# First routing and first experts of a two-layer attention and mixture-of-experts kernel joined in one block, with the first experts' weights loaded during the scatters

## The chip, the cores and the metric

One core of one Trainium2 chip. The metric is the device time of one launch in microseconds (us), lower is better. A time is the median of several runs; a profile is one execution.

## The reference

What is computed, per layer, on x of 4 batches x 512 tokens x 256 features (all float32):

```python
x = x + L0_xattn(layernorm(x), ctx)      # 16 heads of 16, output product and bias
x = x + L0_ffn(layernorm(x))             # 64 experts, top 4, room for 256 tokens each
x = x + L1_xattn(layernorm(x), ctx)      # 16 heads of 64
x = x + L1_ffn(layernorm(x))             # 8 experts, top 1, and a dense branch
```

The part that the change touches is the feed-forward network of layer 0:

```python
logits = x @ router_w                                  # 2048 x 64
top_p, top_i = top_k(softmax(logits), 4)
buf[expert_id, pos] = x[token_idx]                     # 64 experts x 256 rows x 256
h1 = einsum('ech,ehf->ecf', buf, w1)                   # w1: 64 x 256 x 256
g = silu(h1[..., :128]) * h1[..., 128:]
y = einsum('eci,eih->ech', g, w2)                      # w2: 64 x 128 x 256
out[token_idx] += y[expert_id, pos] * prob
```

## The kernel before, in words

The kernel is written by hand for the five engines, stage by stage. A stage is a function that allocates its SBUF tiles, PSUM banks and semaphores and opens one `nc.Block()`, in which every engine has its own program. Within a block engines wait for each other by semaphores that the code names; at the end of a block all engines meet (each runs a drain, GpSimd gathers them and lets them go), and the next stage begins. The order of the work of an engine is the order in which its program is written. Six stages follow each other in `build` (L1859 on): projections, masked attention of layer 0, routing of layer 0, experts of layer 0, attention of layer 1, tail.

**`route0_stage`** (L732) goes over the four batches b. TensorE turns the attention's output (`turn_o`) and multiplies it by the output weights (`product`), VectorE adds it to x (`add`), normalizes it (`norm`), picks the four best experts (`pick`) and works out the slot of every token (`place`, whose last instruction is L644). SyncE's program (L756) saves each sum to memory (L761) and at its end waits for these saves. GpSimd's program (L769) waits for `placed` of batch b and issues 16 indirect DMAs (L773), each of which scatters 128 rows of the normalized x (`xn[b]`) to the slots of `scratch_xe`; they add to the semaphores `scattered0` and `scattered1`, and GpSimd waits for both before the block ends. VectorE's `place(b)` waits for the scatters of batch b - 2. In between TensorE makes keys and values for layer 1 (`KeyValue.make`, L681, 46 pieces), ScalarE copies each out of PSUM (L718) and saves it (L710), with four buffers: a copy waits for the save of four pieces before.

**`experts0_stage`** (L931) goes over the 64 experts, four at a time (`DEEP` = 4, `BODIES` = 16). For expert e SyncE loads 256 rows of `scratch_xe` (L956) and the weights `w1` (L958) and `w2` (L959) into buffer e % 4; TensorE turns the rows (`turn`, L972), VectorE copies them out of PSUM (L1056), TensorE multiplies by `w1` (`first`, L983), ScalarE takes the silu (L1024), VectorE the product with the gate (L1062), TensorE multiplies by `w2` (`second`, L992), ScalarE copies the result and stores it (L1030, L1032). SyncE's loop runs over all 16 bodies:

```python
with sp.Fori(0, BODIES) as body:
    for i in range(DEEP):
        e = body * DEEP + i
        sp.wait_ge(s["turned"], e + 1)
        sp.dma_start(rows[i][:, :, :], at(x_in, e)).then_inc(s_rows[i], 16)
        sp.wait_ge(s["y"], e + 1)
        sp.dma_start(w1[i][:, :, :], ...).then_inc(s_w[i], 16)
        sp.dma_start(w2[i][:, :], ...).then_inc(s_w[i], 16)
```

TensorE adds `DEEP` to `turned` and `y` when its program of the stage begins, so SyncE's first four experts find their waits met from then on. The tiles of the routing are given up before those of the experts are allocated.

Of the kernel before, what the change touches and what calls it, by code (L numbers as in the profile page):

```python
# [5 lines left out]
P = 128  # L6
B, S, D = 4, 512, 256
# [30 lines left out]
class Store:  # L38


    def __init__(self, nc, ctx, prefix):
        self.nc, self.ctx, self.prefix = nc, ctx, prefix
# [4 lines left out]
    def ps(self, name, shape=(P, 512), dt=F32):  # L47
        return self.ctx.enter_context(self.nc.psum_tensor(f"{self.prefix}_ps_{name}", list(shape), dt))
# [683 lines left out]
def route0_stage(nc, c, io, d):  # L732

    R = NT * TOP0
    with ExitStack() as ctx:
        st = Store(nc, ctx, "r0")
        s = st.sems("o_turned oT_out x_in2 x_in3 product summed normed turned xT_out logits maxed exped picked counted placed "
                    "scattered0 scattered1 x_saved0 x_saved1")
        wo, wr, bo = c["wo0"], c["wr0"], c["bo0"]
        oT, x4 = st.sb("oT", [P, KD, S]), [c["x_first"][i] for i in range(2)]  # L740
        x1, xn = [st.sb(f"x1{i}", [P, NT, D]) for i in range(2)], [st.sb(f"xn{i}", [P, NT, D]) for i in range(B)]
        xT = st.sb("xT", [P, KD, S])
        nb = norm_buffers(st)
        r = Router(nc, st, c, E0, TOP0, CAP0)
        slot_write = [st.sb(f"slot_write{i}", [P, R], U32) for i in range(2)]
        ps_y = [st.ps(f"y{i}") for i in range(2)]
        ps_x = [st.ps(f"x{i}") for i in range(KD)]
        ps_l, ps_p = st.ps("l"), st.ps("p")
        kv = KeyValue(nc, st, c, d, 0, KV_EARLY, [st.ps(f"k{i}") for i in range(2)],
                      [st.sb(f"kv{i}", [P, S])[:, :] for i in range(4)])  # L750
        logits = ps_l[:, 0:NT * E0].rearrange("p (t e) -> p t e", t=NT)
        s_x, s_scattered = (s["x_saved0"], s["x_saved1"]), (s["scattered0"], s["scattered1"])

        with nc.Block() as block:
            @block.sync
            def _(sp):  # L756
                def leave_sum(b):
                    sp.wait_ge(s["summed"], b + 1)
                    if b + 2 < B:
                        sp.dma_start(x4[b % 2], io["x"][b + 2].rearrange("(t p) f -> p t f", p=P)).then_inc(s[f"x_in{b + 2}"], 16)  # L760
# [1163 lines left out]
```

## Time and profile before

| | us |
|---|---|
| three runs | 1468.82, 1471.08, 1471.26 |
| median | 1471.08 |
| profiled execution, whole time | 1470.88 |
| its span in the profile | 1468.9 |
| TensorE (PE) busy | 1385.1, 94% of the span |
| VectorE (DVE) busy | 777.2, 53% |
| ScalarE (ACT) busy | 657.4, 45% |
| GpSimd (POOL) busy | 549.8, 37% |
| mean granted TensorE clock | 0.976 of full |

Times within the profile count from the span's start. PE is TensorE's matmuls, PEld its weight loads, which run beside them; a float32 matmul can show as more records than the code has calls. SPq, ACTq, POOLq and so on are the sequencers of the engines: DMA issues, waits, branches and drains stand there and do not count as busy. The routing of layer 0 runs from about 328 to 450, its experts from about 456 to 677.

### The profile page before, as it was taken

The numbers are of one execution on the slowest core, as the hardware profiler recorded it, in microseconds if no ns is written. First come the engines' busy times: TensorE is split into PE (matmuls) and PEld (weight loads), VectorE is DVE, ScalarE is ACT, GpSimd is POOL, SyncE is SP. The second block draws the span as 40 slices with busy tenths as digits, with TensorE's granted clock in tenths as the row PEclk, the third lists the DMA queues.
The fourth block names the chain that finished last, engine by engine and source line by source line (L and its number), as shares of the span: only waits on it lengthen the run. The fifth ranks groups of instructions, "written<-read, shape, count | busy, mean of one in ns | idle before, by whom it ended". The sixth has DMA issues, their size and how long they took to land. (4 is left out here: it accounts for less than half of the span.)

```text
span 1468.9 us, 23084 instructions
## 1 busy us (share of the span) xinstructions
PE 1385.1 (94%) x7248; PEld 914.2 (62%) x7248; DVE 777.2 (53%) x2162; ACT 657.4 (45%) x1443; POOL 549.8 (37%) x719
## 2 busy tenths in 40 slices
PE   7779999989995999998899999999999999999997
PEld 4456666757663777776444444444544677667886
DVE  7557777756821333332577677677656386521111
ACT  3446666653331232332466666666666203332221
POOL 0177878750771000003355645634434101223111
PEclk9989999999996999999999999999999999999999
DMA  7786464503664898987723211210010342112450
GB/s 254 229 235 198 149 203 157 180 16 116 236 235 162 281 285 280 285 282 254 248 62 104 65 56 67 79 58 29 30 58 1 58 173 72 40 38 84 148 166 25
DMA packets 176501, 209.31 MB, mean 142 GB/s; under 512 B 25285, under 2 KB 149993, under 8 KB 176400
## 3 DMA queue, kind: packets, MB, share of 16 engines
q1 hardware_dynamic: 141328, 153.93, 33.2%
q10 hardware_dynamic: 26624, 33.56, 6.3%
q0 software_dynamic: 8448, 20.55, 4.2%
q8 instruction: 53, 0.87, 0.3%
q14 instruction: 48, 0.39, 0.1%
HBM read 125.57 MB, written 84.97 MB: 143 GB/s over the span
## 5 line engine op out<-in xcount | busy, mean ns | idle before, releaser
L1219 POOL TENSOR_SCALAR a_prob<-a_prob,a_recip 128x512 f32<-128x512 f32 x256 | 174.9, 695 | 210.5 <-DVE a_recip L1352 210.0
L1420 ACT ACTIVATE a_prob<-a_ps_s,a_nmax 128x512 f32<-128x512 f32 x256 | 174.2, 686 | 89.5 <-DVE a_nmax L1347 79.5
L565 ACT ACTIVATE a_pT<-a_ps_t 128x512 f32<-128x512 f32 x256 | 150.3, 601 | 101.3 <-PE a_ps_t L505 91.9
L485 POOL TENSOR_SCALAR a_low<-a_low,a_nmax 128x512 f32<-128x512 f32 x256 | 174.1, 697 | 56.4 <-DVE a_nmax L542 56.2
L1347 DVE TENSOR_REDUCE a_nmax<-a_ps_s 128x1 f32<-128x512 f32 x256 | 163.8, 682 | 49.3 <-PE a_ps_s L1265 49.0
L1274 PEld LDWEIGHTS a_ps_t<-c_ident,a_prob 128*128 128x128 f32 x1024 | 109.9, 141 | 103.9 <-issue 62.4
L505 PE MATMUL a_ps_t<-c_ident,a_low 128*128 128x128 f32 x1024 | 155.3, 274 | 1.6 <-POOL a_low L485 1.6
L505 PEld LDWEIGHTS a_ps_t<-c_ident,a_low 128*128 128x128 f32 x1024 | 129.1, 142 | 25.7 <-POOL a_low L485 4.1
L1274 PE MATMUL a_ps_t<-c_ident,a_prob 128*128 128x128 f32 x1024 | 140.8, 280 | 3.8 <-POOL a_prob L1219 3.4
L1056 DVE COPY e_xT<-e_ps_x 128x512 f32<-128x512 f32 x64 | 44.3, 692 | 185.2 <-PE e_ps_x L972 185.2
L983 PE MATMUL e_ps_h<-e_xT,e_w 128*128 128x256 f32 x512 | 130.9, 400 | 3.1 <-DMA e_w<-in_L_ffn_w 1.1
L1361 DVE COPY a_pT<-a_ps_t 128x512 f32<-128x512 f32 x128 | 88.3, 690 | 85.2 <-PE a_ps_t L1274 84.9
L1265 PE MATMUL a_ps_s<-a_kT,a_qT 64*128 64x512 f32 x512 | 129.1, 622 | 2.3 <-ACT a_prob L1420 1.6
L1305 PE MATMUL a_ps_o<-a_pT,a_v 128*64 128x512 f32 x512 | 123.8, 605 | 1.3 <-ACT late_o L1440 1.3
L983 PEld LDWEIGHTS e_ps_h<-e_xT,e_w 128*128 128x128 f32 x512 | 94.1, 194 | 35.6 <-DVE e_xT L1056 13.4
L497 PE MATMUL a_ps_s<-a_ks,a_qs 96*128 96x512 bf16 x256 | 99.4, 390 | 17.8 <-DMA a_ks<-scratch_kp 17.8
L542 DVE CUSTOM_DVE_ANT_0 a_low<-a_ps_s,c_maskb 128x512 f32<-128x512 f32 x128 | 84.2, 690 | 42.7 <-PE a_ps_s L497 42.5
L1203 POOL DMA_INDIRECT late_o<-scratch_y,c_slots x16 | 15.6, 973 | 235.5 <-POOLq L1893 230.9
L542 DVE CUSTOM_DVE_ANT_0 a_low<-a_ps_s,a_maskb 128x512 f32<-128x512 f32 x128 | 84.1, 690 | 30.7 <-PE a_ps_s L497 30.7
L1430 ACT COPY a_pT<-a_ps_t 128x512 f32<-128x512 f32 x128 | 75.0, 586 | 48.6 <-PE a_ps_t L1274 48.6
L773 POOL DMA_INDIRECT scratch_xe<-r_xn,r_slot_write x64 | 64.1, 1002 | 64.2 <-DVE r_slot_write L644 45.6
L1265 PEld LDWEIGHTS a_ps_s<-a_kT,a_qT 64*128 64x128 f32 x512 | 44.4, 187 | 54.4 <-issue 48.6
(282 smaller groups left out, 2142.0 us busy)
## 6 DMA issues: line engine op xcount, KB each, us to landing
scratch_xe<-a_blank SPq DMA_DIRECT2D x36, 512.0 KB, 4.7
e_rows<-scratch_xe SPq DMA_DIRECT2D x64, 256.0 KB, 4.0
e_w<-in_L_ffn_w SPq DMA_DIRECT2D x64, 256.0 KB, 2.9
scratch_y<-e_y ACTq DMA_DIRECT2D x64, 256.0 KB, 3.9
e_w<-in_L_ffn_w SPq DMA_DIRECT2D x64, 128.0 KB, 3.3
a_kT<-scratch_kT SPq DMA_DIRECT2D x16, 512.0 KB, 3.6
a_v<-scratch_v SPq DMA_DIRECT2D x16, 512.0 KB, 4.5
a_qs<-scratch_qp SPq DMA_DIRECT2D x96, 64.0 KB, 3.1
```

The source lines that it names most:

```text
L485: nc.gpsimd.tensor_scalar(low[u % LOW][:, :], low[u % LOW][:, :], -1.0, nmax[:, u:u + 1], ALU.mult, ALU.add).then_inc(s["shifted"], 1)
L497: nc.tensor.matmul(ps_s[u % SB][:, :], qs[n % 2][:, h, t * P:(t + 1) * P], ks[n % 2][:, h, :], start=True, stop=True).then_inc(s["scores"], 1)
L505: op = nc.tensor.transpose(ps_t[w % TB][:, k * P:(k + 1) * P], low[w % LOW][:, k * P:(k + 1) * P], c["ident"][:, :])
L542: nc.vector.tensor_tensor_reduce(out=low[u % LOW][:, :], in0=ps_s[u % SB][:, :], in1=maskb[b % 2][:, t, :], scale=-1.0, scalar=3.0e38, op0 ...
L565: nc.scalar.activation(pT[n % 2][h][:, :, t * P:(t + 1) * P], ps_t[w % TB][:, :].rearrange("p (k s) -> p k s", k=NT), ACT.Exp).then_inc(s[ ...
L983: last = nc.tensor.matmul(ps_h[i % 2][:, m * CAP0:(m + 1) * CAP0], w1[i][:, k, m * I0:(m + 1) * I0], xT[i % 2][:, k, :], start=k == 0, sto ...
L1219: nc.gpsimd.tensor_scalar(prob[w % PROBS][:, h, :], prob[w % PROBS][:, h, :], recip[:, 2 * w + h:2 * w + h + 1], 1.0, ALU.mult, ALU.mult). ...
L1265: nc.tensor.matmul(ps_s[u % 2][h][:, :], qT[n % 2][rows_h, a, t * P:(t + 1) * P], kT[n % 2][rows_h, a, :], start=True, stop=True).then_inc ...
L1274: op = nc.tensor.transpose(ps_t[h][:, k * P:(k + 1) * P], prob[w % PROBS][:, h, k * P:(k + 1) * P], c["ident"][:, :])
L1305: op = nc.tensor.matmul(ps_o[h * DH1:(h + 1) * DH1, :], v[n % 3][:, k, head * DH1:(head + 1) * DH1], pT[pair % 2][:, h, k, :], start=k == ...
L1347: nc.vector.tensor_reduce(nmax[:, 2 * u + h:2 * u + h + 1], ps_s[u % 2][h][:, :], AX, ALU.max, negate=True).then_inc(s["maxed"], 1)
L1420: nc.scalar.activation(prob[u % PROBS][:, h, :], ps_s[u % 2][h][:, :], ACT.Exp, bias=nmax[:, 2 * u + h:2 * u + h + 1], accum_out=total[:, ...
```

## The change

The two stages become one block. `route0_stage` and `experts0_stage` no longer open a block; each allocates its tiles and returns a function that writes its programs into a given block, and `build` calls the two one behind the other, so every engine runs its experts' program straight behind its routing program. The tiles of both are allocated at once (`ctx` is held open over both), the PSUM banks are given up in between and allocated anew (`banks`), so that the experts' banks lie on the routing's. GpSimd no longer waits for the scatters; `route0_stage` returns the two semaphores with their counts, and SyncE waits for them in the experts' program. SyncE's first body is written out ahead of the loop: the weights of experts 0 to 3 first, then the wait for the scatters, then the four row loads; the loop starts at body 1. All else is the same code at another indentation, and left out of the diff:

```diff
 class Store:
-    def __init__(self, nc, ctx, prefix):
-        self.nc, self.ctx, self.prefix = nc, ctx, prefix
+    def __init__(self, nc, ctx, prefix, banks=None):
+        self.nc, self.ctx, self.prefix, self.banks = nc, ctx, prefix, banks or ctx
...
-        return self.ctx.enter_context(self.nc.psum_tensor(f"{self.prefix}_ps_{name}", list(shape), dt))
+        return self.banks.enter_context(self.nc.psum_tensor(f"{self.prefix}_ps_{name}", list(shape), dt))
...
-def route0_stage(nc, c, io, d):
+def route0_stage(nc, c, io, d, ctx, banks):
...
-    with ExitStack() as ctx:
-        st = Store(nc, ctx, "r0")
+    st = Store(nc, ctx, "r0", banks)
...
-        with nc.Block() as block:
+    def programs(block):
...
-                for i in range(2):
-                    pool.wait_ge(s_scattered[i], 16 * R * B // 2)
...
+    return programs, [(s_scattered[i], 16 * R * B // 2) for i in range(2)]
...
-def experts0_stage(nc, c, io, d):
+def experts0_stage(nc, c, io, d, ctx, banks, scattered):
...
-    with ExitStack() as ctx:
-        st = Store(nc, ctx, "e0")
+    st = Store(nc, ctx, "e0", banks)
...
-        with nc.Block() as block:
+    def programs(block):
             @block.sync
             def _(sp):
-                with sp.Fori(0, BODIES) as body:
+            for i in range(DEEP):
+                sp.dma_start(w1[i][:, :, :], io["L0_ffn_w1"][i].rearrange("(k p) f -> p k f", p=P)).then_inc(s_w[i], 16)
+                sp.dma_start(w2[i][:, :], io["L0_ffn_w2"][i]).then_inc(s_w[i], 16)
+            for signal, count in scattered:
+                sp.wait_ge(signal, count)
+            for i in range(DEEP):
+                sp.dma_start(rows[i][:, :, :], x_in[i]).then_inc(s_rows[i], 16)
+            with sp.Fori(1, BODIES) as body:
...
+    return programs
...
-            for stage in (project_stage, masked_attention_stage, route0_stage, experts0_stage):
+            for stage in (project_stage, masked_attention_stage):
                 stage(nc, c, io, d)
+            with ExitStack() as ctx:
+                with ExitStack() as banks:
+                    route, scattered = route0_stage(nc, c, io, d, ctx, banks)
+                with ExitStack() as banks:
+                    experts = experts0_stage(nc, c, io, d, ctx, banks, scattered)
+                with nc.Block() as block:
+                    route(block)
+                    experts(block)
```

SyncE at the seam, before: the last saves of sums (L761), the block's end (L754), then the loop over the bodies.

```order
L761 DMA scratch_x<-r_x 128x4x256 [waits r0_summed] x2
L754 UNCONDITIONAL_BRANCH [waits r0_x_saved1,r0_x_saved0]
L950 UNCONDITIONAL_BRANCH [waits barrier_Pool_Activation_PE_DVE_SP_release]
L952 UNCONDITIONAL_BRANCH
L952 ISA
L956 ISA [waits e0_turned]
L956 DMA e_rows<-scratch_xe 128x2x256
L958 DMA e_w<-in_L_ffn_w 128x2x256 [waits e0_y]
L959 ISA
L959 DMA e_w<-in_L_ffn_w 128x256
```

And with the change (L760 is the save of a sum, L951 and L952 the weights, L956 the rows).

```order
L760 DMA scratch_x<-r_x 128x4x256 [waits r0_summed] x2
L948 UNCONDITIONAL_BRANCH [waits r0_x_saved1,r0_x_saved0]
L951 DMA e_w<-in_L_ffn_w 128x2x256
L952 DMA e_w<-in_L_ffn_w 128x256
...
L952 DMA e_w<-in_L_ffn_w 128x256
L956 DMA e_rows<-scratch_xe 128x2x256 [waits r0_scattered1,r0_scattered0]
L956 DMA e_rows<-scratch_xe 128x2x256 x3
L957 UNCONDITIONAL_BRANCH
```

The eight weight loads stand ahead of the first row load, and the wait for the end of the block is gone from between them.

GpSimd at the same place, before: the last scatters, the wait for their landing at the block's end, and then, as it has no work in the experts' stage, the way out of that one.

```order
L773 DMA scratch_xe<-r_xn,r_slot_write 16384x256 [waits r0_placed]
L773 DMA scratch_xe<-r_xn,r_slot_write 16384x256 x15
L754 UNCONDITIONAL_BRANCH [waits r0_scattered1,r0_scattered0]
L1893 ISA [waits barrier_Pool_Activation_PE_DVE_SP_gather]
```

And with the change.

```order
L772 DMA scratch_xe<-r_xn,r_slot_write 16384x256 [waits r0_placed]
L772 DMA scratch_xe<-r_xn,r_slot_write 16384x256 x15
L1906 UNCONDITIONAL_BRANCH
L1898 ISA [waits barrier_Pool_Activation_PE_DVE_SP_gather]
```

The wait for the scatters is no longer GpSimd's.

TensorE at the seam, before: the last keys and values, the block's end, the first transposes of expert 0 and its first product.

```order
L692 MATMUL r_ps_k<-c_w_kv,c_ctx 128x256 x3
L754 UNCONDITIONAL_BRANCH
L961 UNCONDITIONAL_BRANCH [waits barrier_Pool_Activation_PE_DVE_SP_release]
L972 MATMUL e_ps_x<-c_ident,e_rows 128x128 [waits e0_xT_out,e0_rows0]
L972 MATMUL e_ps_x<-c_ident,e_rows 128x128 x3
L983 MATMUL e_ps_h<-e_xT,e_w 128x256 [waits e0_gated,e0_xT_out,e0_w0]
```

And with the change (L977 the transposes, L988 the product).

```order
L692 MATMUL r_ps_k<-c_w_kv,c_ctx 128x256 x3
L966 UNCONDITIONAL_BRANCH
L977 MATMUL e_ps_x<-c_ident,e_rows 128x128 [waits e0_xT_out,e0_rows0]
L977 MATMUL e_ps_x<-c_ident,e_rows 128x128 x3
L988 MATMUL e_ps_h<-e_xT,e_w 128x256 [waits e0_gated,e0_xT_out,e0_w0]
```

TensorE goes from the last keys and values to its wait for the rows of expert 0, with one branch and no meeting of the engines between.

## Rows read from the trace of the kernel before

**Rows 1.** The page's slices: TensorE's busy tenths and granted clock, 40 equal slices.
```profile
PE   7779999989995999998899999999999999999997
...
PEclk9989999999996999999999999999999999999999
```

**Rows 2.** Waits, 443 to 470: who waited for whom; us, times, longest.
```profile
PE e_ps_x L972 <- DMA e_rows<-scratch_xe: 15.4, 1, 15.4
...
PE e_ps_h L983 <- DMA e_w<-in_L_ffn_w: 1.1, 1, 1.1
```

**Rows 3.** Timeline, 425 to 475: start, us, instruction, idle before and who ended it.
```profile
447.48 0.98 POOL L773 DMA_INDIRECT scratch_xe<-r_xn,r_slot_write  x1 [0.30 <-issue]
456.00 0.40 SPq L956 DMA_DIRECT2D e_rows<-scratch_xe  x1
...
458.78 1.11 PE L972 MATMUL e_ps_x<-c_ident,e_rows 128*128 128x128 f32 x4 [15.45 <-DMA e_rows<-scratch_xe]
...
459.93 0.69 DVE L1056 COPY e_xT<-e_ps_x 128x512 f32<-128x512 f32 x1 [39.75 <-PE e_ps_x L972]
...
460.96 3.78 PE L983 MATMUL e_ps_h<-e_xT,e_w 128*128 128x256 f32 x8 [1.07 <-DMA e_w<-in_L_ffn_w]
...
466.43 3.75 PE L983 MATMUL e_ps_h<-e_xT,e_w 128*128 128x256 f32 x8 [0.83 <-issue]
```

**Rows 4.** Line 754, the block's end, 440 to 460: count, ns min/median/max, first and last start.
```profile
L754 POOLq COMPARE_BRANCH  x1: 38/38/38, 450.0 to 450.0; - x1
L754 POOLq DRAIN  x1: 5289/5289/5289, 450.1 to 450.1; - x1
L754 SPq EVENT_SEMAPHORE  x1: 17/17/17, 455.6 to 455.6; - x1
```

**Rows 5.** Line 773, the scatters, 365 to 449; idle by releaser; issue to landing.
```profile
L773 POOL DMA_INDIRECT scratch_xe<-r_xn,r_slot_write x64: 980/980/1552, 365.1 to 447.5; - x64
...
  issue: 18.6, 61
...
DMA to landing us min/median/max: 2.3/2.7/4.7
```

**Rows 6.** Rows of expert 0, 455 to 457: issue to landing.
```profile
L956 SPq DMA_DIRECT2D e_rows<-scratch_xe x1: 402/402/402, 456.0 to 456.0; - x1
...
DMA to landing us min/median/max: 2.7/2.7/2.7
```

**Rows 7.** Line 754 again, 300 to 460: SyncE leaves its routing program.
```profile
L754 SPq COMPARE_BRANCH  x1: 33/33/33, 390.5 to 390.5; - x1
```

**Rows 8.** Windows: busy by engine, clock, DMA share, GB/s.
```profile
core 0: us, PE busy (x) PEld busy (x) DVE busy (x) ACT busy (x) POOL busy (x), PEclk, DMA share, GB/s
390.50:400.50 10.00, 8.47 (x44) 5.69 (x43) 8.58 (x36) 2.34 (x4) 7.87 (x8) 1.00 0.65 238
```

**Rows 9.** Line 710, saves of keys and values, 385 to 443.
```profile
L710 ACTq DMA_DIRECT2D scratch_kT<-r_kv x15: 326/326/327, 386.3 to 441.7; - x15
...
DMA to landing us min/median/max: 2.0/2.1/2.9
```

**Rows 10.** Line 959, `w2` of the first four experts, 455 to 464.
```profile
DMA to landing us min/median/max: 3.5/4.1/4.6
```

**Rows 11.** Timeline, 402 to 421: slot words ready, and batch 2's first scatter.
```profile
403.20 0.17 DVE L644 SCALAR_TENSOR_TENSOR r_slot_write<-r_over,r_slot 128x16 uint32<-128x16 f32 x1
...
407.43 0.98 POOL L773 DMA_INDIRECT scratch_xe<-r_xn,r_slot_write  x1 [0.30 <-issue]
...
419.91 0.28 DVE L644 SCALAR_TENSOR_TENSOR r_slot_write<-r_over,r_slot 128x16 uint32<-128x16 f32 x1
```

**Rows 12.** Waits, 471 to 676, in the experts' stage: TensorE's longest.
```profile
PEld e_ps_h L983 <- DVE e_xT L1056: 13.4, 42, 0.3
```

**Rows 13.** Windows around TensorE's pause; columns as in rows 8.
```profile
446.40:458.70 12.30, 0.00 (x0) 0.00 (x0) 0.00 (x0) 1.28 (x1) 1.76 (x2) 0.50 0.19 64
458.70:470.30 11.60, 9.62 (x26) 7.15 (x27) 1.71 (x3) 0.47 (x2) 0.00 (x0) 0.50 0.67 211
470.30:483.40 13.10, 12.99 (x66) 10.37 (x65) 4.07 (x8) 3.79 (x8) 0.00 (x0) 1.00 0.71 225
```

**Rows 14.** Timeline, 480 to 484: an expert at full clock.
```profile
480.03 0.60 PE L972 MATMUL e_ps_x<-c_ident,e_rows 128*128 128x128 f32 x4
...
481.41 1.99 PE L983 MATMUL e_ps_h<-e_xT,e_w 128*128 128x256 f32 x8
```

More of the change, by code:

```diff
@@ new lines, in route0_stage @@
+    st = Store(nc, ctx, "r0", banks)
+    s = st.sems("o_turned oT_out x_in2 x_in3 product summed normed turned xT_out logits maxed exped picked counted placed "
+                "scattered0 scattered1 x_saved0 x_saved1")
+    wo, wr, bo = c["wo0"], c["wr0"], c["bo0"]
+    oT, x4 = st.sb("oT", [P, KD, S]), [c["x_first"][i] for i in range(2)]
+    x1, xn = [st.sb(f"x1{i}", [P, NT, D]) for i in range(2)], [st.sb(f"xn{i}", [P, NT, D]) for i in range(B)]
+    xT = st.sb("xT", [P, KD, S])
+    nb = norm_buffers(st)
@@ L859, in _ @@
                 kv.take(act, 1)
-                product_in(1)
-                kv.take(act, 1)
-                for b in range(B):
-                    turned_out(b)
+                if b + 2 < B:
+                    exponentials(b)
+                    product_in(b + 2)
                     kv.take(act, 1)
-                    if b + 2 < B:
-                        exponentials(b)
-                        product_in(b + 2)
-                        kv.take(act, 1)
-                        kv.take(act, 3)
-                    else:
-                        exponentials(b)
-                        kv.take(act, 5)
-                    kv.take(act, 2)
@@ new lines, in experts0_stage @@
+    st = Store(nc, ctx, "e0", banks)
+    s = st.sems("turned xT_out h silu gated y y_out " +
+                " ".join(f"w{i} rows{i} saved{i}" for i in range(DEEP)))
+    rows = [st.sb(f"rows{i}", [P, HALVES, D]) for i in range(DEEP)]
+    w1 = [st.sb(f"w1{i}", [P, KD, 2 * I0]) for i in range(DEEP)]
+    w2 = [st.sb(f"w2{i}", [P, D]) for i in range(DEEP)]
+    y = [st.sb(f"y{i}", [P, HALVES, D]) for i in range(DEEP)]
+    xT = [st.sb(f"xT{i}", [P, KD, CAP0]) for i in range(2)]
+    sg, g = [st.sb(f"sg{i}", [P, CAP0]) for i in range(2)], [st.sb(f"g{i}", [P, CAP0]) for i in range(2)]
```

527 lines of the change are left out of this document (261 added, 266 removed).

## The prediction

> **What bounds the kernel now.** I read the page's slices first: TensorE is busy nine tenths or more nearly everywhere, and the slice that holds the seam between the first routing and the first experts is one of the few holes, with the clock down in it [rows 1]. So the kernel is TensorE's, and a change there is worth what it takes out of a hole. The table of waits around the seam names the hole: one pause of 15.4 us until the first rows of expert 0 land, and 1.1 us more until its weights land [rows 2]. The timeline then gives the order: last scatter issued on GpSimd at 447.48, first row load on SyncE at 456.00, first expert transpose on TensorE at 458.78; 458.78 - 15.45 = 443.33 is where TensorE finished the routing [rows 3]. Last, the instructions of the block's end: GpSimd has passed its wait for the scatters' landing when its branch runs at 450.0; then it stands in a drain of 5.289 us from 450.1, and SyncE is let go at 455.6 [rows 4]. The reader is to see that of the 15.4 us some 6.7 are real work of other engines (scatters until 450.0) and 2.8 the row load, and that the 6 between are neither: nothing that expert 0 needs is made in them.
>
> **What the change removes.** SyncE no longer passes the block's end. It waits itself for the 64 scatters and issues the four row loads. The scatters' landing is seen at 450.0 [rows 4]; the wait ends and the first row load goes out there, against 456.00 [rows 3]. Term 1: 456.0 - 450.0 = **6.0 us**. Bounds: 5.4, if SyncE needs from its wake-up to the issue what it needs now from its release (456.00 - 455.6 = 0.4, register work of the loop, which the change has not got there) with 0.2 more for its second wait, and 6.2, if GpSimd's own wait and branch cost it 0.15 which SyncE does not pay. I take 6.0, as GpSimd's branch is a like instruction after a like wait. GpSimd's drain stays, but at the end of the joined block, 220 us later, and starts at once after the last scatter: the whole experts' stage hides it. If that cover were gone it would cost its 5.3 us again.
>
> First I weigh the end of the scatter. Its row ends at 447.48 + 0.98 = 448.46 [rows 3], and the wait behind it only at 450.0; landings of these scatters take 2.3 to 4.7 us from issue, 2.7 in the middle [rows 5]. Taking the row's end as the release would make term 1 7.5 us; the sum goes by 450.0. The Trainium skill, "Perfetto Trace Analysis", section "DMA Instruction — SWDGE (GPSIMD)", says that such a row ends when the descriptors are written and not when the data have moved; by that rule, too, 450.0 and not 448.46 is the point, and the trace agrees with 1.5 us between them.
>
> **What it moves: the weights.** Now row load and weights alternate on SyncE, and TensorE waited 1.07 us for the weights after the transposes of expert 0 [rows 3]. With the weights there, the next thing that is late is the copy of the transposes on VectorE, 459.93 + 0.69 = 460.62 [rows 3]. Term 2: 460.96 - 460.62 = 0.34, less about 0.06 from semaphore to matmul: **0.3 us** (bounds 0 and 0.4). The row load itself took 2.7 us to land with weights right behind it [rows 6]; now rows follow it in the same way. I leave it at 2.7 (bounds: 0.5 less, 0.5 more).
>
> The eight weight loads go out when SyncE has seen the last sum saved, at 390.5 [rows 7], and take about 8 x 0.6 us to issue. They are 4 x (128x2x256 + 128x256) words = 1.57 MB. In 390.5 to 400.5 the DMA engines are busy 0.65 at 238 GB/s [rows 8], so about 128 GB/s are left: some 12 us, until 403. That is 47 us before anybody wants them. What they can disturb: (a) scatter issues on GpSimd, which run back to back, 64 with a median of 0.98 us and 18.6 us of gaps over 61 of them, 0.30 each, all the way to the end [rows 5], so any delay there is on the path. The longest of them is 1.55. If all eight in 390.5 to 400.5 took that, it would be 8 x 0.57 = 4.6. I take 0: 61 of the 64 have nothing ahead of them but the issue gap, and the median is the 0.98 of the shortest, in stretches with and without other transfers. (b) the saves of keys and values, on which ScalarE and through it TensorE wait. They land in 2.0 to 2.9 us [rows 9]; weight loads that crowd each other take 3.5 to 4.6 [rows 10]. Even 2.5 us more, fully exposed, is covered: slot words of batch 2 are ready at 403.20 + 0.17 and wanted at 407.43, a cushion of 4.1, those of batch 3 at 420.19, some 8 us before GpSimd comes to them [rows 11]. TensorE has 443.33 to 452.8. So (b) costs 0.
>
> **What stays.** The experts' stage is TensorE's: in 471 to 676 no wait for a DMA is in the table, its longest there is 13.4 us in 42 pieces on VectorE's copy [rows 12]. The loop from expert 4 on is the same with the same waits. ScalarE's table load and the branches that fall away lie in TensorE's pause. All later stages start at the next block's end, so the shift is carried to the end.
>
> **The clock.** TensorE's granted clock is 0.50 (1.2 GHz) from 446.4 to 458.7 and still to 470.3, then 1.00 (2.4 GHz) [rows 13]. After the change the pause is 452.8 - 443.3 = 9.5 us; the fall came 3.1 us into it, so it comes as before. Four expert transposes took 1.11 against 0.60 later, eight records of the first product 3.78 against 1.99 [rows 3, 14]: 2.3 us per expert. I take the same 11.6 us of slow start after the restart, term 3: 0.
>
> **Sum:** 6.0 + 0.3 = 6.3. The profiled execution took 1470.88 us (span 1468.9), 0.2 below the median 1471.08; 1471.08 - 6.3 = **1464.8**.
>
> **The rivals.**
> 1. Clock back earlier. If it rises before the second expert's product (466.43 now), that one's 1.8 and a transpose's 0.5 are saved: 1462.5. For: nothing in the rows ties the rise to the restart, and the three executions before spread over 2.4 us (1468.82 to 1471.26), as one expert more or less would. The Trainium skill, "TensorE: Matmul & The Clock Gate", section "Part 1: The HAM clock gate", says the monitor runs free and does not restart with the work; the one rise here cannot show it. Chance 0.2.
> 2. Clock back later, by one expert: 1467.1. With the weights already there TensorE's start is denser than now, which speaks against. Chance 0.1.
> 3. The change does not do what it says: something else of the block's end holds the first rows (instructions to be fetched for the joined program, the drain on GpSimd delaying SyncE's loads). Against: the wait and the load stand one behind the other on SyncE. 1470 to 1471. Chance 0.05.
> 4. Slower: the weights stand in front of the saves of keys and values. If a save waits out the whole 12.3 us of weight transfer, ScalarE, then TensorE, then VectorE's slot words of batch 2 come 12.3 late, 8.2 over the cushion of 4.1, and GpSimd's scatters all move: 6.3 gained, 8.2 lost, 1473. It decides from 4.1 us of delay on, turns the sign at 10.4, and passes 0.2% at 13.3. Against: the last 512 KB save of a sum, in the same stretch, ran with saves that took at most 2.9 [rows 9]. Chance 0.04. The Trainium skill, "DMA: Bandwidth & Descriptors", "Queues, rings and completion order", speaks for some of it: an engine shares itself in turns between queues, and an increment lands only behind all earlier writes of that engine. That would lengthen each save by a share, not by the whole load.
>
> Forecast itself: 0.61.
>
> **How the numbers follow.** 0.2% is 2.9 us, about what a measurement of this kernel can tell from no change. Faster by more: forecast, rivals 1 and 2 (4.0 us, 0.27%), 0.91, less a little for half-gains under (a): 0.90. Within: rival 3 and most of 4: 0.07. Slower: 0.03. Range: 1462.0 (rival 1 with term 1 at its upper end) to 1467.6 (rival 2 with term 1 short by 0.5), leaving out about 0.15.
>
> **What the profile after would show.** The first row load on SyncE within 0.3 us of the last scatter's landing and TensorE's first expert transpose 2.7 to 3 us behind; the pause 9 to 10 us instead of 15.4; no wait for weights before expert 0's product; eight weight loads between 390 and 397; last scatter still issued at 447.5 (a later one is (a) or rival 4); slot words at 403.4 and 420; a drain of some us on GpSimd that nobody waits for; the clock's rise about 11 us after TensorE's restart. I am wrong if the last scatter goes out later, if the row loads come before or long after its landing, or if the experts' stage, 471 to 676, grows.

## The result, and the profile after

The change took **1460.85 us** (median of five runs, 1458.93 to 1463.34), the kernel before 1469.07 on the same chip (five runs, 1467.40 to 1471.26). The ratio is 0.9946, 95% interval 0.9931 to 0.9961: 7.9 us less, between 5.7 and 10.1. It is faster, as forecast, and the interval holds the 6.3 of the sum; but the time lies 1.15 us below the low end of the range. In a later comparison the change stands at 1462.35 (11 runs, 1458.56 to 1465.45) and the kernel before at 1469.52 (34 runs, 1464.07 to 1476.28), ratio again 0.9946, 0.9927 to 0.9965. A third comparison, on another chip, has 1469.86 (23 runs) for the kernel before. The profiled execution of the change took 1462.63 us, with a span of 1460.9.

The page of the change, parts 1 and 2:

```profile
span 1460.9 us, 23046 instructions
PE 1382.2 (95%) x7248; PEld 913.2 (63%) x7248; DVE 776.8 (53%) x2162; ACT 657.4 (45%) x1443; POOL 549.6 (38%) x719
...
PE   7779999999996999998799999999999999999997
...
PEclk9979999999997999999999999999999999999999
```

The hole in the slice of the seam is smaller, but it is still there, with the clock down in it [rows 1]. The timeline of the change at the seam shows what became of the pause:

```profile
447.67 0.98 POOL L772 DMA_INDIRECT scratch_xe<-r_xn,r_slot_write  x1 [0.30 <-issue]
450.14 1.91 SPq L956 DMA_DIRECT2D e_rows<-scratch_xe  x4
452.90 1.12 PE L977 MATMUL e_ps_x<-c_ident,e_rows 128*128 128x128 f32 x4 [9.38 <-DMA e_rows<-scratch_xe]
454.05 0.69 DVE L1061 COPY e_xT<-e_ps_x 128x512 f32<-128x512 f32 x1 [33.68 <-PE e_ps_x L977]
454.84 3.75 PE L988 MATMUL e_ps_h<-e_xT,e_w 128*128 128x256 f32 x8 [0.83 <-issue]
460.28 3.75 PE L988 MATMUL e_ps_h<-e_xT,e_w 128*128 128x256 f32 x8 [0.83 <-issue]
```

Counted from the last scatter, the first expert transposes stood 458.78 - 447.48 = 11.30 us behind it [rows 3] and now stand 452.90 - 447.67 = 5.23 behind: 6.07 less. The product of expert 0 stood 2.18 behind the transposes and now stands 1.94 behind: 0.24 less. The product no longer waits for a DMA, and the four row loads go out in one piece of 1.91 us, with no waits between them. VectorE's copy is what comes last before the product. The rows' landing takes 452.90 - 450.14 = 2.76 us, as it did.

GpSimd's drain at the joined block's end, and SyncE's release there:

```profile
L1906 POOLq DRAIN  x1: 20692/20692/20692, 433.3 to 433.3; - x1
...
L1906 SPq EVENT_SEMAPHORE  x1: 17/17/17, 671.3 to 671.3; - x1
```

The drain's row begins early, at 433.3, but it ends at 433.3 + 20.7 = 454.0, which is 5.3 us behind the end of the last scatter's row (447.67 + 0.98 = 448.65). It is the drain of [rows 4] in another place; nobody waits for it, as its block ends at 671.3. Before, the experts' stage ended at 677.5: 6.2 us later.

The clock, in the windows of the change (columns: window, its length, busy us of PE, PEld, DVE, ACT, POOL with counts, granted clock, share of the DMA engines, GB/s):

```profile
446.40:452.80 6.40, 0.00 (x0) 0.00 (x0) 0.00 (x0) 1.28 (x1) 1.95 (x2) 0.56 0.38 128
452.80:464.10 11.30, 9.54 (x26) 7.15 (x27) 1.71 (x3) 0.42 (x2) 0.00 (x0) 0.50 0.24 75
464.10:477.20 13.10, 12.99 (x66) 10.38 (x65) 4.07 (x8) 3.85 (x8) 0.00 (x0) 1.00 0.69 222
```

It falls in the pause as before and comes back 11.3 us after TensorE's restart, against 11.6 [rows 13]. So the first two experts run at the lower of the two levels (3.75 us for a product, against 1.99 at full clock [rows 14]). That the two lengths are so near each other is the luck of this pair, as the profiles of both kernels below show.

Of the 8.0 us between the two profiled spans the seam gives 6.2. Nearly all of the rest lies in the last stage, which neither diff nor order touches: 309.76 us before, 308.08 after. The two kernels there, first before:

```profile
1204.20:1211.00 6.80, 6.80 (x14) 3.55 (x14) 5.67 (x24) 0.69 (x1) 0.00 (x0) 0.50 0.63 224
1211.00:1218.00 7.00, 7.00 (x17) 3.04 (x16) 5.86 (x26) 2.75 (x4) 0.00 (x0) 1.00 0.00 0
```

and after:

```profile
1198.00:1201.40 3.40, 3.40 (x9) 1.85 (x9) 2.50 (x14) 0.00 (x0) 0.00 (x0) 0.51 1.05 374
1201.40:1211.40 10.00, 10.00 (x25) 4.50 (x24) 8.78 (x34) 4.12 (x6) 0.00 (x0) 1.00 0.03 9
```

The reader is to see that TensorE is busy without a gap in both, and that the half clock lasts 6.8 us in one and 3.4 in the other: at half speed, the 3.4 more cost 1.7 us. Whether that belongs to the change was the first question for the runs.

### The profile page after: what moved, and what is told of

Read it like the earlier page. It is cut to its first block and busy times, and to the rows that moved or that the text cites. A ratio compares the mean times of both kernels' runs of the same rounds, so it can differ in the third digit from the quotient of the medians.

```text
span 1460.9 us, 23046 instructions
## 1 busy us (share of the span) xinstructions
PE 1382.2 (95%) x7248; PEld 913.2 (63%) x7248; DVE 776.8 (53%) x2162; ACT 657.4 (45%) x1443; POOL 549.6 (38%) x719
## 5 line engine op out<-in xcount | busy, mean ns | idle before, releaser
L988 PE MATMUL e_ps_h<-e_xT,e_w 128*128 128x256 f32 x512 | 130.9, 400 | 2.9 <-issue 1.7
L988 PEld LDWEIGHTS e_ps_h<-e_xT,e_w 128*128 128x128 f32 x512 | 94.2, 194 | 35.2 <-DVE e_xT L1061 13.4
```

What stands on the lines that cost most here:

```text
L988: last = nc.tensor.matmul(ps_h[i % 2][:, m * CAP0:(m + 1) * CAP0], w1[i][:, k, m * I0:(m + 1) * I0], xT[i % 2][:, k, :], start=k == 0, sto ...
```

## Experiments

**The theories.** Theory A: the change acts at the seam alone, by taking SyncE past the block's end (6.0) and the weights ahead of the rows (0.3); what else differs between two profiles is half-clock stretches that come out longer or shorter from one execution to the next. Theory B: the joined program itself makes the rest, so that it is there in each execution of the change and in none of before. Theory C came up on the way: that the clock's rise hangs on its fall, 17 us behind it, and not on TensorE's restart, so that the slow start behind the seam is longer with the change. Its rival, theory D, is that the rise falls by chance in both kernels alike. The marks that tell A from B stand in one table, under the profiles of both kernels below.

### The change once more

No edit.

> The changed kernel once more. Theory A (the change is worth 6.1 to 6.3 us at the seam, and the rest of the first comparison was the clock elsewhere, above all a half-clock stretch at layer 1's routing that lasted 7.0 us before and 3.4 after): the seam's marks come back to 0.1 us (first row load 450.1, first expert transpose 452.9), and the whole time falls anywhere from 1459 to 1465, 5 to 9 below the kernel before. Theory B (the change itself takes 8 us, 1.7 of them in the last stage): the half-clock stretch at layer 1's routing is the short one again, and the whole time is 8 below the kernel before, within 1.

1462.35 us over 11 runs, 0.9946 (0.9927 to 0.9965). The seam is the same (last scatter to transposes 5.18), the last stage is again the short one (308.10), but the attention of layer 1 took 483.05 us here against 480.42. So a stage of one kernel can differ by 2.6 us between executions.

### SyncE waits for the scatters at the block's end (before, one wait moved)

```diff
 @block.sync
...
                 for i in range(2):
                     sp.wait_ge(s_x[i], 16 * B // 2)
+                for i in range(2):
+                    sp.wait_ge(s_scattered[i], 16 * R * B // 2)
 @block.gpsimd
...
-                for i in range(2):
-                    pool.wait_ge(s_scattered[i], 16 * R * B // 2)
```

> The kernel before, with two blocks as it was, but SyncE and not GpSimd waits for the scatters at the first block's end. Theory A (GpSimd's drain runs 5.3 us from its last instruction, whatever has landed): the drain starts at 448.5 and not at 450.1, ends at 453.8, SyncE is released at about 454.0 instead of 455.6 and the kernel gains 1.6 us, 1467.5 against 1469.1. Rival (the drain waits for something 5 us behind the last landing): release at 455.6 as before, no gain. Rival that the wait on GpSimd is all that counts: release at 450.2, gain 5.4.

The block's end in this kernel:

```profile
L754 POOLq DRAIN  x1: 20695/20695/20695, 433.1 to 433.1; - x1
...
L754 SPq COMPARE_BRANCH  x1: 33/33/33, 450.0 to 450.0; - x1
...
L754 SPq EVENT_SEMAPHORE  x1: 17/17/17, 453.9 to 453.9; - x1
```

SyncE has passed its waits at 450.0, the instant at which GpSimd passed them before, and is then held until 453.9 by GpSimd's drain, which ends at 433.1 + 20.7 = 453.8. The release moved from 455.6 to 453.9: with no wait ahead of it the drain starts at once, and its 5.3 us are counted from the last scatter and not from its landing. The first transposes stand 9.77 us behind the last scatter instead of 11.30. The measured time is 1467.12 us (12 runs), 0.9987 (0.9972 to 1.0002): 1.5 us less on the marks and 2.4 between the medians, with an interval that takes in no difference, so the gain is read from the trace and not from the times. Of the change's 6.1 at the seam this simple edit gets a quarter; the drain, not the landing, is what then bounds it.

### The change without the early weights

```diff
-            for i in range(DEEP):
-                sp.dma_start(w1[i] ...).then_inc(s_w[i], 16)
-                sp.dma_start(w2[i] ...).then_inc(s_w[i], 16)
             for signal, count in scattered:
                 sp.wait_ge(signal, count)
-            for i in range(DEEP):
-                sp.dma_start(rows[i] ...).then_inc(s_rows[i], 16)
-            with sp.Fori(1, BODIES) as body:
+            with sp.Fori(0, BODIES) as body:
```

> One block and SyncE's wait as in the change, but no early weights: SyncE's loop runs over all bodies, rows and weights of expert 0 alternating as before. Theory A (block's end 5.9, weights 0.3): first row load at 450.3 (0.2 of register work), first transposes 453.0, expert 0's product 2.2 behind them instead of 1.94, so 0.3 to 0.5 slower than the change. Rival (the early weights are what pays): near the time of the kernel before, 1468.

```profile
449.87 0.40 SPq L956 DMA_DIRECT2D e_rows<-scratch_xe  x1
...
452.54 1.12 PE L972 MATMUL e_ps_x<-c_ident,e_rows 128*128 128x128 f32 x4 [9.63 <-DMA e_rows<-scratch_xe]
...
455.05 1.22 PE L983 MATMUL e_ps_h<-e_xT,e_w 128*128 128x256 f32 x2 [1.40 <-DMA e_w<-in_L_ffn_w]
```

1463.38 us (12 runs), 0.9961 (0.9946 to 0.9976). The transposes stand 5.48 behind the last scatter, so nearly all of the gain is there without the weights; the product waits 1.40 us for them again and stands 2.51 behind the transposes. That is 0.6 more than in the change, where 0.3 to 0.5 was expected: the wait for the weights was 0.3 longer here than in the first profile of the kernel before. In seven executions of the kernel before the product stands 1.94 to 2.87 behind the transposes, so 2.51 is nothing unusual.

### Only the early weights (two blocks as before)

```diff
+    def preload(block):
+        @block.sync
+        def _(sp):
+            for i in range(DEEP):
+                sp.dma_start(w1[i] ...).then_inc(s_w[i], 16)
+                sp.dma_start(w2[i] ...).then_inc(s_w[i], 16)
...
+                with nc.Block() as block:
+                    route(block)
+                    preload(block)
+                with nc.Block() as block:
+                    experts(block)
```

GpSimd waits for the scatters at the end of the first block, as before; the tiles are shared as in the change.

> Two blocks and GpSimd's wait as before, with the weights of experts 0 to 3 loaded by SyncE at the end of the first block. Theory A: the block's end stands at 455.6, the first row load comes right behind it at 455.7 (no register work), transposes 458.5; 0.3 + 0.3 = 0.6 us faster than the kernel before. Rival (the early weights are what pays): 5 to 6 us faster.

```profile
456.55 1.91 SPq L962 DMA_DIRECT2D e_rows<-scratch_xe  x4
459.24 1.12 PE L983 MATMUL e_ps_x<-c_ident,e_rows 128*128 128x128 f32 x4 [15.07 <-DMA e_rows<-scratch_xe]
...
461.19 1.19 PE L994 MATMUL e_ps_h<-e_xT,e_w 128*128 128x256 f32 x2 [0.83 <-issue]
```

1468.44 us (12 runs), 0.9989 (0.9972 to 1.0006). The pause of 15 us is back, the wait for the weights is gone. The transposes stand 10.92 behind the last scatter (11.30 before), as the register work ahead of the first row load is gone, and the product 1.95 behind them (2.18 before): 0.6 us on the marks, 0.2 of it the wait for the weights, which the times do not tell from nothing. The block's end is the change's gain, and the weights are its small change.

### The weights between the wait and the rows

```diff
+            for signal, count in scattered:
+                sp.wait_ge(signal, count)
             for i in range(DEEP):
                 sp.dma_start(w1[i] ...).then_inc(s_w[i], 16)
                 sp.dma_start(w2[i] ...).then_inc(s_w[i], 16)
-            for signal, count in scattered:
-                sp.wait_ge(signal, count)
```

> The change with the eight weight loads put behind SyncE's wait for the scatters, ahead of the four row loads. Theory A (from the scatters' landing on, every DMA issue of SyncE ahead of the first row load is on TensorE's path): eight issues of 0.6 us, first row load at 454.9 instead of 450.1, first transposes at 457.7 to 458.5, 5 us behind the change, so 1466 to 1468: what the block's end gave is given back. Rival (issue time is hidden, only landing counts): transposes within 1.5 us of the change.

```profile
450.36 0.37 SPq L953 DMA_DIRECT2D e_w<-in_L_ffn_w  x1
...
454.24 1.97 SPq L956 DMA_DIRECT2D e_rows<-scratch_xe  x4
...
458.75 1.12 PE L977 MATMUL e_ps_x<-c_ident,e_rows 128*128 128x128 f32 x4 [14.99 <-DMA e_rows<-scratch_xe]
```

1467.87 us (12 runs), 0.999 (0.9975 to 1.0006): the ratio of the change was 0.9946, so most of its gain is gone, and what is left is not told from nothing. The eight issues take 454.24 - 450.36 = 3.9 us, and the rows behind them land after 4.5 instead of 2.8, so the transposes stand 10.87 behind the last scatter, 5.6 later than in the change. The order of two waits and eight loads on SyncE decides what the change is worth.

### Twice the traffic under the scatters

```diff
+            for i in range(DEEP):
+                for t in (y[i], rows[i]):
+                    sp.dma_start(t[:, :, :], io["L0_ffn_w1"][i] ...).then_inc(s["extra"], 16)
             for i in range(DEEP):
                 sp.dma_start(w1[i] ...).then_inc(s_w[i], 16)
                 sp.dma_start(w2[i] ...).then_inc(s_w[i], 16)
+            sp.wait_ge(s["extra"], 16 * 2 * DEEP)
```

The eight loads go into tiles that are overwritten before they are read.

> The change with eight more loads of 256 KB (2.1 MB, to tiles that are not in use yet) ahead of the weights, so 3.7 MB instead of 1.6 MB run beside the scatters and the saves of keys and values. Theory A (what runs there is covered): last scatter issued within 0.3 us of 447.3, same time as the change. Rival 4 of the prediction (loads in front of saves delay the slot words, cushion 4.1 us): last scatter issued later than 447.7, by up to 8 us, and the kernel slower by as much.

Two windows of this kernel, and its scatters (columns of the second: count, min/median/max ns, first and last start):

```profile
390.00:400.00 10.00, 8.47 (x42) 5.28 (x41) 8.96 (x32) 2.34 (x4) 7.62 (x8) 1.00 1.03 360
400.00:410.00 10.00, 10.00 (x51) 7.44 (x50) 4.83 (x26) 5.04 (x15) 7.81 (x8) 1.00 1.07 397
```

```profile
L772 POOL DMA_INDIRECT scratch_xe<-r_xn,r_slot_write x64: 979/979/1558, 362.9 to 445.2; - x64
```

The DMA engines are full for 20 us, single saves of keys and values land after up to 7.4 us, and still the scatters run 82.3 us from first to last, as in the change (447.7 - 365.3 = 82.4). The slot words of batch 2 are ready 73.5 us behind the release of the routing (400.98 and 327.5), as they are in the change (403.39 and 329.9). The time is 1462.18 us (12 runs), 0.9957 (0.9942 to 0.9972); the change's interval, 0.9927 to 0.9965, overlaps with it. The Trainium skill, "DMA: Bandwidth & Descriptors", section "Queues, rings and completion order", says that an engine takes its queues in turns; the saves fit that, with 7.4 us at most while the engines were full for 20. The fourth rival did not come even with twice its traffic: GpSimd's chain did not move, and the issue of a scatter stays at 0.98 in the median.

### More profiles of both kernels

To tell theory A from B, and then C from D, six more executions of the kernel before and four of the change were profiled. No edit in any of them.

> The kernel before, one more look. Theory A (the clock's stretches fall by chance): the last stage, from its release to the end, takes 308.1 or 309.8 us, and either of them comes up in several looks; transposes of expert 0 to the product of expert 8 take anything from 16.7 to 19.5; last scatter to first transposes 11.0 to 11.3 always. Theory B (the kernel before always pays the long stretch): 309.8 in every look.

> As the look before it: Theory A 308.1 or 309.8 in the last stage by chance, Theory B always 309.8.

> As the two looks before it: Theory A 308.1 or 309.8 in the last stage by chance, Theory B always 309.8.

> The kernel before, one more look. Theory C: the rise 17 us after the fall, transposes to the product of expert 8 in 16.7 to 17.4, with a rare longer one as in the first profile (19.4). Theory D: as often 19 as 17.

> The kernel before. Theory C 16.7 to 17.4 from transposes to the product of expert 8, with a rare 19.4, Theory D as often 19 as 17.

> The kernel before. Theory C 16.7 to 17.4 from transposes to the product of expert 8, with a rare 19.4, Theory D as often 19 as 17.

> The changed kernel, one more look. Theory C (the rise hangs on the fall, not on the restart): the clock rises 17 us after its fall, transposes of expert 0 to the product of expert 8 take 18.9 to 19.2 us. Theory D (chance): 16.7 to 19.4 as in the kernel before. All other stages as in the kernel before: 199.3, 480.4 or 483.1, 308.1 or 309.8.

> As the look before it: Theory C 18.9 to 19.2 from transposes to the product of expert 8, Theory D 16.7 to 19.4.

> As the two looks before it: Theory C 18.9 to 19.2, Theory D 16.7 to 19.4.

> The changed kernel, a fourth new look. Theory C 18.9 to 19.2 from transposes to the product of expert 8, Theory D 16.7 to 19.4.

The texts above speak of the product of expert 8; the mark that they mean, and that was read, is the product of expert 4, the fifth in order and the first of the loop. In the first profile of before it stands at 478.20, 19.42 behind the transposes at 458.78, with the products of experts 0 to 3 at 460.96, 466.43, 471.60 and 474.83.

Marks of these executions, in us: time of the last scatter; from it to the first expert transposes; from those to the product of the fifth expert (expert 4), which holds the slow start; the stretch of half clock at the seam, read from windows of 0.4 us; attention of layer 1; last stage; span. The run with twice the traffic counts as the change here.

| execution | last scatter | to transposes | to fifth product | half clock from, to | attention | last stage | span |
|---|---|---|---|---|---|---|---|
| before, profiled first | 447.48 | 11.30 | 19.42 | 446.5, 470.4 | 480.58 | 309.76 | 1468.9 |
| before, profile 1 | 445.21 | 11.17 | 17.12 | 445.4, 462.4 | 480.58 | 308.08 | 1462.5 |
| before, profile 2 | 447.38 | 11.24 | 16.69 | 446.9, 463.9 | 483.24 | 308.09 | 1467.0 |
| before, profile 3 | 448.48 | 11.23 | 17.42 | 448.5, 465.6 | 480.32 | 309.78 | 1467.5 |
| before, profile 4 | 447.76 | 11.28 | 19.83 | 447.1, 471.0 | 480.45 | 308.07 | 1467.7 |
| before, profile 5 | 447.23 | 11.46 | 16.78 | 447.1, 464.2 | 480.47 | 309.77 | 1466.1 |
| before, profile 6 | 445.81 | 11.31 | 20.05 | 445.4, 469.3 | 480.37 | 309.77 | 1467.7 |
| change, profiled first | 447.67 | 5.23 | 19.14 | 447.1, 464.2 | 480.42 | 308.08 | 1460.9 |
| change once more | 446.96 | 5.18 | 18.90 | 445.9, 462.9 | 483.05 | 308.10 | 1462.6 |
| twice the traffic | 445.22 | 5.19 | 19.24 | 444.8, 461.9 | 480.37 | 308.07 | 1458.5 |
| change, profile 1 | 448.23 | 5.30 | 19.10 | 447.7, 464.7 | 480.46 | 309.77 | 1463.2 |
| change, profile 2 | 445.34 | 5.47 | 16.45 | 445.4, 455.6 | 482.92 | 308.09 | 1458.6 |
| change, profile 3 | 445.39 | 5.18 | 19.23 | 445.0, 462.0 | 480.49 | 308.07 | 1458.7 |
| change, profile 4 | 449.12 | 5.30 | 19.26 | 448.9, 465.9 | 480.33 | 308.08 | 1462.5 |

The second column is the change: 11.17 to 11.46 against 5.18 to 5.47, with nothing between. The third, the attention and the last stage overlap. The last stage has two lengths, 308.1 and 309.8; the longer one came in four of seven executions of before and in one of seven of the change, so B's claim, that it belongs to one of the kernels, falls. In the first new profile of the kernel before its half-clock stretch is the short one:

```profile
1199.70:1203.10 3.40, 3.40 (x8) 1.85 (x9) 2.50 (x14) 0.00 (x0) 0.00 (x0) 0.50 1.04 372
```

Whether the odds are the same in both kernels is more than seven executions can tell. The mean spans are 1466.8 and 1460.7, 6.1 apart: 6.0 by the second column, 0.7 by the last stage, 0.2 by the time of the last scatter, less 0.6 by the third column and 0.3 by the attention.

Three of these executions in windows. First the second such profile of the change, with 16.45:

```profile
450.80:455.60 4.80, 3.96 (x11) 3.05 (x12) 0.69 (x1) 0.00 (x0) 0.00 (x0) 0.50 0.52 170
455.60:467.40 11.80, 10.86 (x56) 8.56 (x55) 4.02 (x8) 2.92 (x7) 0.00 (x0) 1.00 0.44 134
```

and the second and sixth such profile of the kernel before:

```profile
446.90:458.60 11.70, 0.00 (x0) 0.00 (x0) 0.00 (x0) 1.28 (x1) 1.16 (x2) 0.50 0.19 61
458.60:463.90 5.30, 4.45 (x12) 3.45 (x13) 0.69 (x1) 0.00 (x0) 0.00 (x0) 0.50 0.96 290
463.90:475.30 11.40, 10.47 (x53) 8.14 (x52) 3.87 (x8) 2.76 (x7) 0.00 (x0) 1.00 0.66 205
```

```profile
445.40:457.10 11.70, 0.00 (x0) 0.00 (x0) 0.00 (x0) 1.28 (x1) 1.08 (x2) 0.50 0.18 61
457.10:469.20 12.10, 9.49 (x25) 7.08 (x26) 1.71 (x3) 0.39 (x1) 0.00 (x0) 0.50 0.63 200
469.20:477.20 8.00, 7.89 (x42) 6.15 (x40) 2.90 (x6) 2.43 (x6) 0.00 (x0) 1.00 0.62 173
```

TensorE's work behind the restart is the same in all of them, yet the rise to 1.00 comes 4.8, 5.3 or 12.1 us behind it. The Trainium skill, "TensorE: Matmul & The Clock Gate", section "Part 1: The HAM clock gate", says that the monitor runs free, so that the point of the change of level varies between runs of one kernel; these rows agree, with 7.3 us between the earliest and the latest.

Theory C does not hold without exception, but counted from the fall the rise is far from arbitrary: it comes 17.1 us behind it in four of seven executions of before and in six of seven of the change. The exceptions are 23.9 us, three times in before, and 10.2, once in the change. The versions above say the same. With a pause of 13.9 to 15.1 us (SyncE's wait at the block's end, only the early weights, the weights behind the wait) the rise came 17.1 us behind the fall each time, and only 5.4 to 5.8 behind the restart; without the early weights it came 13.6 behind the fall and 7.0 behind the restart.

This has a price for the change. The fall comes in the pause of both kernels, 3.0 to 4.3 us into it; the change ends the pause 6 us sooner, but the rise mostly stays where it was, so more of the work is done at half clock. From restart to rise it takes 8.4 us in the mean of the seven executions of before and 10.4 in the change. From the first product to the fifth it takes 15.8 and 16.8: the change loses 1.0 us there and gains 0.4 by the weights (the first product stands 2.34 behind the transposes in the mean of before, 1.95 in the change), which together are the 0.6 of the third column. So of the 6.0 us in the mean the seam keeps 5.4. The size rests on seven executions each, and why the rise came late three times in before and early once in the change stays open.

### TensorE kept busy through the pause (change, 20 matmuls added)

```diff
+FILL = 20
...
             kv.make(pe, KV_EARLY)
+            pe.wait_ge(kv.out, KV_EARLY - 1)
+            for _ in range(FILL):
+                nc.tensor.matmul(kv.banks[0][:, 0:256], c["wk"][:, 0, 0:P], c["ctx"][:, 0, 0, 0:256], start=True, stop=True)
```

Their result lands in a PSUM bank of keys and values that nobody reads again.

> The change with 20 matmuls of 128x256 (8.6 us at full clock) on TensorE between the last keys and values and the first expert, into a bank that nobody reads. Theory A (the half clock after the pause costs 2.3 us for each expert until it rises, about two experts): the clock stays at 1.00 through the seam, the first transposes at 452.9 as in the change, and the loop's first product 4 to 5 us earlier, so 4 to 5 us faster than the change, 1458. Rival (the start of the experts is bound by copies and silu, not by TensorE's clock): 1 us or less.

The windows, and the timeline of TensorE:

```profile
443.00:452.40 9.40, 8.89 (x42) 7.49 (x40) 0.00 (x0) 1.87 (x2) 4.13 (x5) 1.00 0.53 181
452.40:458.00 5.60, 3.88 (x20) 3.13 (x21) 1.71 (x3) 0.38 (x1) 0.00 (x0) 1.00 0.47 159
```

```profile
443.10 8.80 PE L841 MATMUL r_ps_k<-c_ctx,c_w_kv 128*128 128x256 f32 x40
...
452.46 0.65 PE L981 MATMUL e_ps_x<-c_ident,e_rows 128*128 128x128 f32 x4 [0.57 <-DMA e_rows<-scratch_xe]
...
453.94 1.96 PE L992 MATMUL e_ps_h<-e_xT,e_w 128*128 128x256 f32 x8 [0.83 <-issue]
```

1457.7 us (6 runs, 1454.45 to 1458.99), 0.9916 (0.9898 to 0.9934): 4.6 under the change, and 4.5 under the version with twice the traffic, which ran on the same chip. The clock stays at 1.00 through the seam, the product takes 1.96 instead of 3.75, and the fifth product stands 14.55 behind the transposes instead of 19.14: the same 4.6. Of what the change leaves at the seam, 9.4 us between TensorE's last useful matmul and the rows of expert 0, and 4.6 us lost to the slow start, the second can be had without shortening the first. It has the lowest median of this study.

### Useful work into the pause (change, 51 pieces of keys and values instead of 46)

```diff
-KV_EARLY = 46
+KV_EARLY = 51
```

> The change with 51 instead of 46 pieces of keys and values made in the routing: five pieces of 1.72 us, 8.6 us of real work, go from the start of layer 1's attention into TensorE's pause. Theory A: the clock stays up at the seam, 4 to 5 us there as with the filler; at the start of the attention TensorE already waits for the first normalized rows (first transposes at 707.25, 1.9 us idle before), so the 8.6 us are not gained again there, and the longer pause can cost up to 2 us by the clock: 2 to 5 us faster than the change. Rival (TensorE is what bounds the attention's start): 8.6 us more, 13 in all.

The seam, and the start of the next stage:

```profile
443.00:452.40 9.40, 8.39 (x31) 5.54 (x30) 0.00 (x0) 3.33 (x6) 3.92 (x4) 1.00 0.66 229
696.00:709.60 13.60, 6.17 (x13) 3.42 (x14) 5.62 (x25) 0.98 (x2) 3.80 (x4) 0.50 0.85 279
```

```profile
702.64 1.97 PE L1254 MATMUL a_ps_t<-c_ident,c_mask 128*128 128x128 f32 x8 [10.09 <-DVE c_mask L106]
```

1458.45 us (6 runs, 1455.40 to 1463.16), 0.9927 (0.9906 to 0.9947). The clock stays up at the seam as well, and the fifth product stands 15.35 behind the transposes. But the five pieces had been TensorE's work at the start of layer 1's attention, where it now waits 10.1 us for VectorE's masks with the clock down from 696, and the attention took 483.67 us. As 483 also came in profiles of both kernels with 46 pieces, one profile cannot say how much of those 3 us is the moved work. Against the 20 matmuls that nobody reads it is not better, though TensorE has less to do in all; the intervals of the two overlap.

## Why the prediction was right or wrong

**Wrong by its range, and the step that failed is the base of the sum.** "The profiled execution took 1470.88 us ..., 0.2 below the median 1471.08; 1471.08 - 6.3 = 1464.8" took a median of three for the kernel's time. In the comparison with the change the kernel before took 1469.07, over 34 later runs 1469.52, and single ones reach from 1464.07 to 1476.28. Of the 3.95 us between forecast and result 2.0 are the base (1471.08 against 1469.07) and 1.9 the difference between the two kernels (8.2 between medians where I said 6.3). The base alone decides it: counted from 1469.07, the same range would have been 1460.0 to 1465.6 and held 1460.85. With the median of the 11 later runs, 1462.35, the split is 1.6 and 0.9, and the time lies just inside the range. The first profile held part of the reason: of its 1468.9 us, 1.7 were a longer half-clock stretch in the last stage, which I had not looked for. The range took in "the clock" at the seam alone; it should have taken in the other stages: between executions of one kernel the last stage differs by 1.7 us and the attention by up to 2.9. Its low end is also a slip in the sum: 1462.5 less the 0.2 of term 1's upper end is 1462.3, not 1462.0.

That the difference came out larger than 6.3 is not the seam's doing, as the seam keeps 5.4 in the mean of the profiles. The profiled spans are 6.1 apart, the medians of the two comparisons 8.2 and 7.2; 6.1 lies inside both intervals, and no run says what the rest would be.

**Term 1, the block's end: right.** 6.0 forecast, 6.07 between the two profiles, 6.0 between the means of seven executions each. The first row load goes out at 450.14, 2.5 us behind the last scatter's issue (landings of these scatters take from 2.3 us up) and 1.5 behind the end of its row, as the base of the term had it.

**Term 2, the weights: right in the mechanism and near in size.** 0.3 forecast, 0.24 seen in the pair, 0.4 between the means of seven. One trace could not give the size: in the kernel before the product stands 1.94 to 2.87 us behind the transposes, from no wait for the weights at all to 0.9 us of it, and in the change always 1.94 or 1.95. VectorE's copy is next in line, as said.

**Term 3, the clock: 0 was luck.** 11.3 us of slow start against 11.6, so 0 in this pair. But "the same 11.6 us" is no property of the kernel: it was 4.8 to 12.1 in these runs, and the first profile of before was one of the three of seven with the late rise. That "nothing in the rows ties the rise to the restart" was the better reading: in most executions the rise is tied to the fall, 17.1 us behind it, so a restart that comes 6 us sooner buys more work at half clock. In the mean the term is 1.0 us against the change, and not 0. Rival 1's case, an early rise, did occur, in one execution of the change out of seven and four of seven of before. I had priced it as a gain of the change; it is more frequent in the kernel before.

**The weight loads (a and b): right in the result, not in each size.** I had "about 8 x 0.6 us" for the issue. SyncE in the change:

```profile
390.84 0.37 SPq L951 DMA_DIRECT2D e_w<-in_L_ffn_w  x1
...
392.30 1.28 SPq L952 DMA_DIRECT2D e_w<-in_L_ffn_w  x1
...
395.77 0.91 SPq L952 DMA_DIRECT2D e_w<-in_L_ffn_w  x1
```

They took 396.68 - 390.84 = 5.8 us in all. Saves of keys and values then landed in up to 5.2 us where 2.9 was the longest [rows 9], so 2.3 more, inside the 2.5 that I had held covered. The scatters themselves run as before, 82.4 us from first to last in both [rows 5]. The slot words of batch 2 and 3 in the change:

```profile
403.39 0.17 DVE L644 SCALAR_TENSOR_TENSOR r_slot_write<-r_over,r_slot 128x16 uint32<-128x16 f32 x1
...
420.10 0.28 DVE L644 SCALAR_TENSOR_TENSOR r_slot_write<-r_over,r_slot 128x16 uint32<-128x16 f32 x1
```

403.39 and 420.10 against 403.20 and 419.91 [rows 11]: the cushion of 4.1 was not touched.

**Rivals 3 and 4** did not come. The wait and the load stand one behind the other, and nothing else of the joined program held them; and the traffic under the scatters was harmless even at twice its amount. Rival 2, a rise later by one expert than in the first profile, came in none of the seven executions of the change.

## What to carry to other kernels

Where one engine only has to see another's data landed, let it wait for that semaphore itself, and look at what the drain of a block's end costs before believing that the landing is the price. Put ahead of that wait on its queue all that does not depend on it, and nothing between it and the load. Where TensorE's clock falls in the pause, expect to get back less than the pause is shortened by: here 1.0 of 6.0 us went back in the mean, and matmuls that nobody reads, put into the pause, were worth 4.6 more. And before giving an absolute time, look in the trace for half-clock stretches in all stages, since each of them may fall out otherwise in the next execution; and take the base from more than three runs, or forecast the ratio.

## What the runs showed of the hardware that I had not expected

- GpSimd's drain after these indirect DMAs costs 5.3 us whatever stands ahead of it: 450.1 to 455.4 after a wait for the landings [rows 4], and with none to 454.0 in the change and 453.8 with SyncE's wait at the block's end, both 5.3 us behind the end of the last scatter's row. Its row may start as early as 433.3 and last 20.7 us; only its end tells.
- Half-clock stretches move a kernel's time from execution to execution: the last stage differs by 1.7 us, which is what 3.4 us more at half clock cost, and the way from the transposes to the fifth product by up to 3.4. The attention differs by up to 2.9; there the half clock lasted 13.6 to 13.7 us in all in three long executions and 10.2 to 10.3 in two short ones, which is worth 1.7, and the rest is not shown.
- Behind the seam the clock rose 4.8 to 12.1 us after TensorE's restart with the same work, but 17.1 us after its own fall in 13 of 18 profiled executions that had a fall there, whether TensorE had been back at work for 5 us or for 11.
- TensorE paused 9.4 us and ran 11.3 us of slow start behind it, 4.6 us lost; 8.8 us of matmuls that nobody reads bought those 4.6 back.
- A DMA issue on SyncE took 0.37 to 1.28 us while the scatters ran, and 0.49 on average for eight in a row behind them. A row load queued behind those eight landed after 4.5 us instead of 2.8.
